# Layer norms in two steps: variance first, root and inverse some places later in the order

### What is the reference?

```python
def _layernorm(x, axis=-1, eps=1e-05):
    m = jnp.mean(x, axis=axis, keepdims=True)
    v = jnp.var(x, axis=axis, keepdims=True)
    return (x - m) / jnp.sqrt(v + eps)
...
    x = x + jnp.tanh(g_xattn[0]) * _L0_xattn_ref(_layernorm(x, axis=-1), ctx_1024, ctx_1024, ...)
    x = x + jnp.tanh(g_ffn[0]) * _L0_ffn_ref(_layernorm(x, axis=-1), ...)
    return x
```

### Which lines change?

The part of `LV` on ScalarE and VectorE from the root on becomes a step of its own, `LS`. In `plan` it is placed right after `LV` in two places (the first sequence and the last feed-forward), and further down the list in the others. `XN` 2 moves from stage 3 to stage 4, `YN` moves behind `MP` and `KA`, and in stage 3 `QP` and `STK` of the second sequence move behind the loads of X (`XL`).

```diff
-    order = [..., ("LX", 0, 0), ("LV", 0, 0), ("XN", 0, 0), ("KP", 0, 0),
+    order = [..., ("LX", 0, 0), ("LV", 0, 0), ("LS", 0, 0), ("XN", 0, 0), ("KP", 0, 0),
...
-    fill[0] = (sel[1:3] + [("LX", 1, 0), ("LV", 1, 0)] + sel[3:5] + [("XN", 1, 0)] + sel[5:] +
+    fill[0] = (sel[1:3] + [("LX", 1, 0), ("LV", 1, 0)] + sel[3:5] + [("LS", 1, 0), ("XN", 1, 0)] + sel[5:] +
...
-    fill[3] = ([("KP", 1, 1), ("QP", 1, 1), ("STK", 1, 1)] + steps("UT", 0, 4) + [("XL", 2, 0), ("XL", 3, 0), ("CM", 1, 0), ("VM", 1, 0)] +
-               [("LX", 2, 0), ("LX", 3, 0), ("LV", 2, 0), ("XN", 2, 0)])
+    fill[3] = ([("KP", 1, 1)] + steps("UT", 0, 4) + [("XL", 2, 0), ("XL", 3, 0), ("QP", 1, 1), ("STK", 1, 1), ("CM", 1, 0), ("VM", 1, 0)] +
+               [("LX", 2, 0), ("LX", 3, 0), ("LV", 2, 0)])
...
-            fill[n] = ((steps("BASE", 0, NT) + out + project if b == 1 else project + out) +
-                       [("LV", p + 3, 0), ("YN", p, 0), ("MP", b, 0), ("KA", x, 0)])
+            fill[n] = ((steps("BASE", 0, NT) + [("LS", 2, 0)] + out + [("XN", 2, 0)] + project if b == 1 else project + out) +
+                       [("LV", p + 3, 0), ("MP", b, 0), ("KA", x, 0), ("LS", p + 3, 0), ("YN", p, 0)])
...
-            fill[n] = out + [("LV", p + 3, 0), ("MP", b, 0), ("YN", p, 0)]
+            fill[n] = out + [("LV", p + 3, 0), ("MP", b, 0), ("LS", p + 3, 0), ("YN", p, 0)]
...
-    order += [("LV", p + 3, 0), ("YN", p, 0)] + f2[1:] + [("YT", p, 0)]
+    order += [("LV", p + 3, 0), ("LS", p + 3, 0), ("YN", p, 0)] + f2[1:] + [("YT", p, 0)]
...
 # ScalarE
-                if name == "LV":
+                if name == "LS":
                     act.wait_ge(var_ready, b + 1)
                     var, root = roots_of(b)
                     act.activation(root, var, ACT.Sqrt).then_inc(std_ready, 1)
...
 # VectorE, in LV
                     dve.tensor_scalar(var, mean_var[:, :, 1], EPS, None, ALU.add).then_inc(var_ready, 1)
+                elif name == "LS":
                     dve.wait_ge(std_ready, b + 1)
                     if b >= 3:
                         inverse_std(r2, 0, NT)
```

More of the change, by code:

```diff
@@ L105, in plan @@
     dst = steps("DST", 0, 3 * NI)
-    order = [("WARM", 0, 0), ("WT", 0, 1), ("WARM", 0, 1), ("CT", 0, 0), ("LX", 0, 0), ("LV", 0, 0), ("XN", 0, 0), ("KP", 0, 0),
+    order = [("WARM", 0, 0), ("WT", 0, 1), ("WARM", 0, 1), ("CT", 0, 0), ("LX", 0, 0), ("LV", 0, 0), ("LS", 0, 0), ("XN", 0, 0), ("KP", 0, 0),
              ("WT", 0, 0), ("WARM", 0, 2), ("XT", 0, 0), ("PADB", 0, 0), ("QP", 0, 0), ("STK", 0, 0), ("KA", 0, 0)]
```

### What did one profiled run look like?

One profiled execution on the slowest core, in us unless ns is written; L12 is line 12 of the kernel. 1 busy time (PEld: TensorE's weight loads), 2 busy tenths in 40 slices (PEclk: granted clock), 3 DMA queues, 4 the chain that ended last, 5 costly groups with the idle time before them and its releaser, 6 DMA issues.

```text
span 463.5 us, 6568 instructions
## 1 busy us (share of the span) xinstructions
PE 387.3 (84%) x2031; PEld 222.7 (48%) x2031; DVE 288.2 (62%) x980; ACT 205.3 (44%) x346; POOL 188.3 (41%) x320
## 2 busy tenths in 40 slices
PE   8587897786778597798999898889999679789897
PEld 4263533443335354253477464345675333357456
DVE  6669978769985879874463689753648924015001
ACT  4320424369244635266634453656334466622420
POOL 8779334368984485342221134441212512210100
PEclk9788899796798799899999999999999899899999
DMA  8944796900159009455100067820000000000001
GB/s 268 177 118 126 95 193 129 140 2 0 48 71 160 1 4 115 67 76 63 46 14 24 13 85 100 109 32 0 25 24 3 0 2 1 1 22 3 22 3 43
DMA packets 30431, 28.13 MB, mean 61 GB/s; under 512 B 6706, under 2 KB 29688, under 8 KB 30268
## 3 DMA queue, kind: packets, MB, share of 16 engines
q1 hardware_dynamic: 29084, 26.60, 33.7%
q0 software_dynamic: 768, 0.59, 0.7%
q10 hardware_dynamic: 544, 0.52, 0.3%
HBM read 12.62 MB, written 2.10 MB: 32 GB/s over the span
## 4 chain that ended last, share of the span: by engine, by line
PE 56%; DVE 26%; ACT 7%; issue 5%; DMA 3%; POOL 2%; SPq 1%; ACTq 0%; DVEq 0%; POOLq 0%
PE ps_misc L1295 12%; PE ps_misc L1305 12%; DVE ps_sm L947 7%; PE ps_oacc L1268 5%; PE ps_st L1248 5%; PE ps_sm L1224 4%; PE ps_misc L1119 4%; PE ps_misc L1077 3%; PE ps_misc L1285 3%; PE ps_misc L1182 3%; DVE rest L896 2%; ACT probs L791 2%; ACT L791 2%; DVE X L999 2%; DVE qp L901 1%
## 5 line engine op out<-in xcount | busy, mean ns | idle before, releaser
L947 DVE CUSTOM_DVE_ANT_0 ps_sm<-ps_sm,tri 128x384 f32<-128x384 f32 (+3 forms) x256 | 120.2, 513 | 52.0 <-PE ps_sm L1224 50.9
L675 POOL TENSOR_SCALAR_AFFINE_SELECT probs<-probs 128x256 f32<-128x256 f32 (+1 forms) x160 | 60.5, 381 | 213.1 <-ACT probs L791 209.8
L791 ACT ACTIVATE probs<-ps_st 128x512 f32<-128x512 f32 x160 | 89.5, 596 | 70.4 <-PE ps_st L1248 69.4
L1224 PE MATMUL ps_sm<-stack 97*128 97x384 bf16 (+3 forms) x256 | 63.9, 314 | 12.2 <-DVE rowmax L947 10.6
L1248 PE MATMUL ps_st<-stack 100*128 100x512 bf16 (+3 forms) x256 | 60.8, 319 | 15.7 <-ACT probs L791 13.2
L1295 PE MATMUL ps_misc<-xnT,Wu 128*128 128x512 f32 x128 | 58.3, 600 | 4.3 <-ACT hT L808 3.4
L1305 PE MATMUL ps_misc<-Wd,hT 128*128 128x256 f32 x256 | 57.9, 382 | 0.8 <-ACT hT L808 0.8
L1305 PEld LDWEIGHTS ps_misc<-Wd,hT 128*128 128x128 f32 x256 | 47.9, 190 | 9.7 <-ACT hT L808 1.7
L1224 PEld LDWEIGHTS ps_sm<-stack 97*128 97x128 bf16 x256 | 23.7, 101 | 50.3 <-DVE rowmax L947 23.6
L1268 PE MATMUL ps_oacc<-probs,Vs 128*32 128x256 f32 (+3 forms) x512 | 46.1, 455 | 0.2
L1013 DVE TENSOR_TENSOR ob<-ps_misc,X 128x256 f32<-128x256 f32 x16 | 6.8, 424 | 62.5 <-PE ps_misc L1305 62.5
(11 more groups left out here) (153 smaller groups left out, 584.5 us busy)
## 6 DMA issues: line engine op xcount, KB each, us to landing
stack<-kp SPq DMA_DIRECT2D x42, 128.0 KB
stack<-qp SPq DMA_DIRECT2D x42, 128.0 KB
ctxA<-in_ctx_dram SPq DMA_DIRECT2D x8, 512.0 KB, 6.1
X<-in_x_dram SPq DMA_DIRECT2D x4, 512.0 KB, 6.0
out_dram<-ob SPq DMA_DIRECT2D x16, 128.0 KB, 1.7
Wu<-in_L_ffn_W_exp_dram SPq DMA_DIRECT2D x1, 1024.0 KB, 8.0
Wd<-in_L_ffn_W_con_dram SPq DMA_DIRECT2D x1, 1024.0 KB, 10.9
stack<-kp SPq DMA_DIRECT2D x12, 64.0 KB, 3.0
```

The lines of the kernel that those rows point to most:

```text
L675: pool.affine_select(out=v, in_=v, compare_op=ALU.is_ge, fill=0.0, base=0, pattern=[[0, nblk], [1, P]], channel_multiplier=-1).then_inc(ma ...
L791: act.activation(probs[:, T * (n % P_RING):T * (n % P_RING) + T], ST[n % ST_RING][:, :], ACT.Exp, scale=SCALE).then_inc(exp_done, 1)
L947: ins = dve.tensor_tensor_reduce(out=SM[n % SM_RING][:, at:at + w], in0=SM[n % SM_RING][:, at:at + w], in1=tri[:, T - w:T], scale=1.0, sca ...
L1224: ins = pe.matmul(SM[n % SM_RING][:, at:at + w], Qs[b % 2][0:KROWS + 1, hh, P * qt:P * qt + P], Ks[b % 2][0:KROWS + 1, hh, 0:w], start=Tru ...
```

### How fast was the old version?

| | before |
|---|---|
| time, median of 3 runs | 466.32 us (465.39 to 467.27) |
| the profiled execution | 465.26 us, span 463.5 us |
| granted TensorE clock, mean | 0.937 |
| PE (TensorE) busy | 387.3 us, 84% |
| DVE (VectorE) busy | 288.2 us, 62% |
| ACT (ScalarE) busy | 205.3 us, 44% |
| POOL (GpSimd) busy | 188.3 us, 41% |
| chain that ended last | PE 56%, DVE 26%, ACT 7%, issue 5%, DMA 3% |

### Did it help?

Change in run time: +1.6%.

The changed kernel takes 474.05 us (median of 4 runs, 473.83 to 476.7) against 466.79 us for the kernel before on the same chip. The ratio is 1.016, with a 95% interval of 1.0125 to 1.0194: slower by 7.3 us, where 462.5 us and a gain were forecast. The profiled execution took 474.12 us, its span is 472.4 us and its mean granted clock 0.924 (before: 465.26, 463.5 and 0.937).

A forecast was written before the change was run, and what follows sets the result against it. TensorE was taken to set most of the pace, fed by VectorE's row maxima and ScalarE's exponentials. From 466.3 us, 5.5 came off and 1.5 was given back: about 462.5 us, range 458.5 to 467.5.

The forecast's parts named there:

- Freeing ScalarE takes 3 to 4 us off where the third and fourth sequence's variance is made: At that joint variance, asking for X earlier and taking the root a stage later saves TensorE 3 to 4 us.
- Late stack loads as the strongest way to a slower kernel: Second sequence's stack half lands after its first score product wants it; with open table loads, about 469 us; slower chance 0.12.
- TensorE may wait about 1 us for the normalised third sequence: Third sequence normalised just before its transposes: TensorE may wait about 1 us, part of 1 to 2 us given back.
- Open table loads cost part of 1 to 2 us: ScalarE's function table switches, 1.28 us each way, no longer hidden in the variance wait: part of 1 to 2 us lost.
- The other splits give 1 to 2 us: Waits at 180 (TensorE, 1.41 us), 358 (ScalarE, 1.97 us) and others like them together give 1 to 2 us.
- VectorE's waits for the root, about 1 us in all, shrink: VectorE's own waits for the root, 0.27 us each, add up to about 1 us, partly on the path.

### Why was the prediction wrong?

The main cause of the slowdown (474.05 against 466.79 us, 1.6%) is where the third sequence's normalisation was put: just ahead of its transposes, where TensorE had to wait for it and then ran at half clock. With that normalisation alone moved to right behind its inverse, everything else of the change kept, the kernel took 470.14 us against 466.15 us (ratio 1.0072, interval 1.0038 to 1.0107, against 1.0125 to 1.0194 for the whole change). The stretch between ScalarE's copies of the attention output (L799) of groups 3 and 4 fell from 39.84 to 34.13 us with the same 141 matmuls (34.39 us in a second kernel with it early). This one placement is about half of the loss: 0.9 of 1.6 per cent by the ratios, 3.3 of 7.3 us by the medians; the two traces put it at 5.7 us. What the freed ScalarE won just before, 5.6 us, was given back in a wait for a DMA. The other half is smaller parts, in part unexplained. (The ratios are estimates of their own and differ from the quotients of the medians by up to 0.2%.)

- *Freeing ScalarE takes 3 to 4 us off where the third and fourth sequence's variance is made.* The waits did go: 6.50 us of ScalarE for the variance and 4.36 us of TensorE behind it, and group 3's copy came 5.6 us earlier (149.61 against 155.23 us). But that size needed the moved stack loads as well; with only this norm split and the loads early, the stretch up to that copy was 2.6 us shorter (22.37 against 24.98 us). The step that failed is that the gain would last to the end. An earlier start of the next work only asks earlier for what it needs. The second half of the second sequence's stack, the tiles that the score products read, was not there, and TensorE stood 6.67 us for it. In runs with the stack loads early again and that norm still split, TensorE met three other waits instead: 1.98 and 2.12 us for GpSimd's masks, 2.13 us for ScalarE's copy of On, and 2.20 us for the normalised tiles. The kernel took 473.06 us (ratio 1.0107) with the other splits and 470.00 us against 466.15 us (ratio 1.0100) without them.
- *Late stack loads as the strongest way to a slower kernel.* The wait came, but it isn't the cause by itself. The reordering alone took 466.94 against 467.35 us, ratio 1.000 (0.9969 to 1.0031): there ScalarE still held the next work back until the stack had landed. In the changed kernel this wait swallows the 5.6 us gained and little beyond: with the normalisation early, the two stretches up to the copies of groups 3 and 4 are together 53.5 us, against 52.9 us in the kernel before, with a wait of 6.84 us for the stack among them.
- *TensorE may wait about 1 us for the normalised third sequence.* This term was mis-sized most. The wait was 2.21 us. During it the granted clock fell, from 1.00 at 169 to 170 us to 0.50 at 171 to 172 us, the lower of its two levels (1.2 GHz), and it stayed at 0.50 from 172 to 177 us: four matmuls took 3.35 us where they take 1.96 us at full clock. They took 3.34 and 3.09 us behind the same wait in the two kernels with early stack loads. From 166 to 172 us TensorE had been busy for 3.30 of 6 us. In all the late normalisation cost 5.71 us of that stretch, 2.55 idle and 3.16 of slower work. The sum of the forecast had a term for the wait and none for the clock behind it. The Trainium skill, "TensorE: Matmul & The Clock Gate", section "HAM oscillation — how this bites in real kernels", tells of a kernel whose TensorE waits for a DMA in every tile of its loop and then begins the next one throttled. This trace agrees behind the wait of 6.67 us for the stack's DMA (granted clock 0.50 from 158 to 163 us), and shows the same behind the 2.21 us for VectorE.
- *Open table loads cost part of 1 to 2 us.* At the third norm they stood open on ScalarE from 152.32 to 155.12 us, but in the changed kernel TensorE was already standing for the stack. Where the stack was early they did show, as part of the 2.13 us for On. The Trainium skill, "ScalarE: Activation LUTs", section "What ACT_TABLE_LOAD costs", gives about 1283 ns for the load, as the rows here (1.28 us), and 2.66 us for a whole switch with its drain. Here the root begins 1.30 us after the load's start (152.32 to 153.62), so the measured figure is 1.30 us.
- *The other splits give 1 to 2 us.* They gave nothing and cost a little: the feed-forward norms split alone 468.63 against 467.00 us (ratio 1.0033, 1.0010 to 1.0057), the second sequence's norm alone 469.30 against 467.00 us (ratio 1.0041, 1.0021 to 1.0060). TensorE's wait of 1.41 us for a copy held behind the first feed-forward's root did go. But ScalarE still stood 3.01 us for that variance, and TensorE then waited 0.92 us for the exponential behind it. Why the splits cost something is open: no trace shows a wait of that size. They also shift the places of other steps in the woven lists, and what that alone costs wasn't measured. The kernel with both of them and with the late stack loads, but with the third norm whole, took 469.87 against 466.15 us (ratio 1.0084, 1.0053 to 1.0115), so they and the reordering together make up about the other half.
- *VectorE's waits for the root, about 1 us in all, shrink.* They were 1.9 us in seven before and are 3.1 us in five, the longest 1.0 us: this part of the gain didn't come either.

What wasn't run is the third norm split with its normalisation early and the stack loads early too. Whether the 5.6 us can be kept in that way is open.

### What carries over to other kernels?

A wait taken away in the middle of a schedule is a gain only if everything that the next stage asks for is ready that much earlier; before it is counted, look at when each input of the next stage lands, the DMA ones first. When a producer is split from its consumer, move only the part that blocks (here the root) later, and keep the rest (the normalisation) as early as its inputs allow: placed just ahead of its reader it makes a new wait. Price a wait of TensorE with the slower matmuls behind it; here they cost 3.16 us and the wait 2.21 us.

### What was not expected of the hardware?

A wait of 2.21 us on TensorE was followed by at least 5 us at half clock (172 to 177 us), and one list item moved made 3.16 us of difference in busy time for the same 141 matmuls, with another 2.55 us of idle time. And the clock's dips do not fall in the same places in all kernels: the stretch between ScalarE's copies (L799) of groups 7 and 8 took 26.3 us in the kernel before and 27.4 in the changed one at full clock, and 29.1 us, at a mean granted clock of 0.88, in the kernel where only the second half of the second sequence's q projection and stack loads, far ahead of it, had been moved. A difference of 1 to 3 us in one profiled execution proves nothing about an edit elsewhere; the timed medians and the comparison of the same stage over several kernels had to decide.
